# A graph network on one core: the layer-norm output y of seven row tiles by GpSimd instead of VectorE

### What is the reference?

```python
def _L2_gnn_ref(X, S, W1, W2, W3, U1_0, U1_1, U2_0, U2_1, gamma, beta):
    ...
    for s in range(STEPS):
        A = _adj_from_feats(Xa, W1, W2, W3)    # softmax rows, kept up to a sum of P_TOP
        Xf = R @ Xf
        Xa = A @ Xa
        Z = Z + (Xf @ U1s[s] + Xa @ U2s[s])
    Y = X + Z
    mu = Y.mean(axis=-1, keepdims=True)
    var = Y.var(axis=-1, keepdims=True)
    return (Y - mu) * jax.lax.rsqrt(var + LN_EPS) * gamma + beta
...
h = jnp.maximum(_layernorm(x, axis=-1), 0.0)
x = x + _L2_gnn_ref(h, adj, ...)               # x3 below
h = jnp.maximum(_layernorm(x, axis=-1), 0.0)   # h4 below
x = x + _L3_gnn_ref(h, adj, ...)
```

### What was edited?

GpSimd computes y of tiles 0 to 6, in two groups (0 to 3, then 4 to 6), each tile in three operations: (F0 - mean) * inverse deviation, times gamma, plus F1. VectorE keeps the inverse deviations (`y_scale`) and signals them. The statistics and the normalisation of x3 of tiles 0 to 3 begin after pick 9, in place of after pick 8, and the two square roots on ScalarE change places. Tiles 7 to 10 stay as they were.

```diff
@@ LATE_TURNS = range(0, 4) @@
+    Y_BY_POOL = ((0, 4), (4, 7))
@@ gpsimd, behind the search @@
+            e.wait_ge(S["gam_in"], 16)
+            e.wait_ge(S["x_back"], 16)
+            for group, (first, last) in enumerate(Y_BY_POOL):
+                e.wait_ge(S["y_scaled"], group + 1)
+                for t in range(first, last):
+                    step(e.tensor_scalar(F[0][:, t, :], F[0][:, t, :], mean_var[:, t, 0:1], lna[:, t:t + 1], ALU.subtract, ALU.mult))
+                    step(e.tensor_tensor(out=F[0][:, t, :], in0=F[0][:, t, :], in1=gamma_b, op=ALU.mult))
+                    e.tensor_tensor(out=F[0][:, t, :], in0=F[0][:, t, :], in1=F[1][:, t, :], op=ALU.add).then_inc(S["x3_ready"], 1)
             end_stage(e, 10)
@@ scalar @@
             turned(1, 8)
+            root_of(3, 4)
             root_of(4, 0)
-            root_of(3, 4)
             masks(10, NT)
             turned(1, 9)
@@ vector @@
+            def y_scale(first, last):
+                r, q, dst = root[:, first:last], rad[:, first:last], lna[:, first:last]
+                roots[0] += 1
+                e.wait_ge(S["sqrt_out"], roots[0])
+                link(e.reciprocal(dst, r))
+                link(e.tensor_tensor(out=dst, in0=dst, in1=q, op=ALU.mult))
+                link(e.tensor_tensor(out=dst, in0=dst, in1=r, op=ALU.add))
+                e.reciprocal(dst, dst).then_inc(S["y_scaled"], 1)
+
             def at_7():
-                y_end(0, 4)
+                y_scale(0, 4)
 
             def at_8():
+                y_begin(4, 7)
+
+            def at_9():
                 x3_begin(0, 4)
-                y_begin(4, 7)
-
-            def at_9():
+                y_scale(4, 7)
                 x3_end(0, 4)
-                y_end(4, 7)
```

More of the change, by code:

```diff
@@ L52, in build @@
         z_added qk_kept u_in x_spilled pick0 pick1 pick2 pick3 keep_ready gam_in beta_in x_beta
-        x3_ready x_back h4_ready h4_turned h4_copied wh_done wh_kept wa_done wa_kept scores_done scores_kept mask_sign
+        x3_ready y_scaled x_back h4_ready h4_turned h4_copied wh_done wh_kept wa_done wa_kept scores_done scores_kept mask_sign
         ed_turned ed_row wcat_in mask_done rows_out db0_in db1_in dmax_step dmax_kept ab_ready
@@ L1200, in at_7 @@
             def at_7():
-                y_end(0, 4)
+                y_scale(0, 4)
             def at_8():
-                x3_begin(0, 4)
                 y_begin(4, 7)
             def at_9():
+                x3_begin(0, 4)
+                y_scale(4, 7)
                 x3_end(0, 4)
-                y_end(4, 7)
             FINISH_Y = {6: at_6, 7: at_7, 8: at_8, 9: at_9}
```

### What did one profiled run look like?

How to read it: one execution, slowest core, us unless ns; L and a number is a source line. 1 busy time by engine, 2 the same in 40 slices (tenths; PEclk the granted TensorE clock), 3 DMA queues, 4 the chain that set the end, 5 groups by cost and what they waited for, 6 DMA issues and landing times.

```text
span 1756.7 us, 13613 instructions
## 1 busy us (share of the span) xinstructions
PE 1393.7 (79%) x3984; PEld 676.0 (38%) x3984; DVE 1444.5 (82%) x2093; ACT 1093.0 (62%) x1723; POOL 673.7 (38%) x491
## 2 busy tenths in 40 slices
PE   6999989878999541978899998698982019898796
PEld 3444445533444220563344443343541004343342
DVE  6655666369999999966999999999869979888843
ACT  3302225369999999826999999986362016575631
POOL 0000002125756556301656655620000029898830
PEclk9999999998999775989999999799986559999999
DMA  7602322100011000000201011203042010211201
GB/s 293 237 0 77 112 107 83 66 0 1 17 66 66 0 1 0 1 0 1 81 33 34 33 50 59 94 33 116 34 167 78 32 66 32 80 49 52 65 0 64
DMA packets 30143, 104.38 MB, mean 59 GB/s; under 512 B 4944, under 2 KB 5840, under 8 KB 29944
## 3 DMA queue, kind: packets, MB, share of 16 engines
q1 hardware_dynamic: 30072, 103.56, 17.1%
HBM read 97.69 MB, written 5.86 MB: 59 GB/s over the span
## 4 chain that ended last, share of the span: by engine, by line
DVE 38%; PE 35%; issue 10%; POOL 8%; ACT 6%; DMA 2%; SPq 0%; ACTq 0%; DVEq 0%; POOLq 0%
PE ps L1359 10%; DVE ps L1069 8%; POOL arena L461 7%; DVE arena L1069 7%; DVE arena L1259 7%; PE ps L1386 4%; PE ps L1433 4%; PE ps L1592 3%; DVE ps L1181 2%; PE ps L1455 2%; PE ps L1494 2%; PE ps L1403 2%; DVE arena L1325 2%; PE ps L1687 1%; DVE arena L1174 1%
## 5 line engine op out<-in xcount | busy, mean ns | idle before, releaser
L1359 PE MATMUL ps<-arena 128*128 128x512 f32 x858 | 377.7, 596 | 10.4 <-ACT arena L645 7.2
L452 POOL TENSOR_SCALAR arena<-arena 128x1 f32<-128x1 f32 x192 | 188.2, 980 | 253.4 <-ACT arena L567 252.0
L567 ACT ACTIVATE arena<-arena 128x1354 bf16<-128x1354 f32 x192 | 273.5, 1424 | 8.3 <-POOL arena L446 2.4
L1069 DVE SCALAR_TENSOR_TENSOR ps<-arena 128x1354 f32<-128x1354 f32 x168 | 273.8, 1630 | 0.6
L1069 DVE SCALAR_TENSOR_TENSOR arena<-arena 128x1354 bf16<-128x1354 f32 x168 | 272.6, 1622 | 0.4
L575 ACT ACTIVATE arena<-arena 128x1354 bf16<-128x1354 f32 x192 | 270.8, 1410 | 0.0
L1687 PE MATMUL ps<-arena 128*128 128x512 f32 x528 | 216.6, 570 | 45.9 <-ACT arena L837 27.9
L453 POOL TENSOR_SCALAR arena<-arena 128x1 f32<-128x1 f32 x192 | 238.4, 1242 | 18.6
L1359 PEld LDWEIGHTS ps<-arena 128*128 128x128 f32 x858 | 163.1, 191 | 213.2 <-issue 200.2
L461 POOL TENSOR_TENSOR arena<-arena 128x1354 f32<-128x1354 f32 x72 | 221.6, 3114 | 27.8 <-DVE arena L1325 27.8
L1455 PE MATMUL ps<-arena 128*128 128x512 f32 (+2 forms) x568 | 190.2, 486 | 16.5 <-ACT arena L653 8.7
(11 more groups left out here) (193 smaller groups left out, 1924.8 us busy)
## 6 DMA issues: line engine op xcount, KB each, us to landing
arena<-adjT_blocks SPq DMA_DIRECT2D x44, 704.0 KB, 4.1
arena<-score_rows SPq DMA_DIRECT2D x24, 677.0 KB, 4.2
arena<-adj_rows SPq DMA_DIRECT2D x22, 704.0 KB, 4.5
arena<-adjT_rows SPq DMA_DIRECT2D x22, 704.0 KB, 5.6
arena<-L_gnn_U SPq DMA_DIRECT2D x4, 1024.0 KB, 9.4
x_spill<-arena SPq DMA_DIRECT2D x1, 2816.0 KB, 9.1
arena<-x_spill SPq DMA_DIRECT2D x1, 2816.0 KB, 10.6
out<-arena SPq DMA_DIRECT2D x2, 1280.0 KB
```

The lines of the kernel that those rows point to most:

```text
L452: step(e.tensor_scalar(ge[:, c], signs[:, c], float(N), mid[:, c], ALU.add, ALU.mult))
L567: e.activation(ACT_SCRATCH[0], E[:, t, :], ACT.Sign, bias=mid[:, t:t + 1], accum_out=signs[:, t:t + 1]).then_inc(S["act_sum"], 1)
L1069: e.scalar_tensor_tensor(out=OWN_SCRATCH[passes[0] % 2], in0=E[:, t, :], scalar=mid[:, t:t + 1], in1=E[:, t, :], op0=ALU.is_gt, op1=ALU.mu ...
L1359: last = e.matmul(acc, lhs[:, k, :], rhs[:, k, :], start=(k == 0), stop=(k == NT - 1 and not last_open))
```

### How fast was the old version?

| | us |
|---|---|
| median of 3 runs | 1757.78 (1756.28 to 1757.78) |
| the profiled execution's own time | 1758.47 |
| its span in the trace | 1756.7 |
| VectorE (DVE) busy | 1444.5 (82%) |
| TensorE (PE) busy | 1393.7 (79%) |
| ScalarE (ACT) busy | 1093.0 (62%) |
| GpSimd (POOL) busy | 673.7 (38%) |

### Faster or slower?

Run time stayed within half a per cent, up by 0.27%.

| | us |
|---|---|
| median of 9 runs | 1762.52 (1759.50 to 1763.72) |
| the kernel before beside it, 9 runs | 1757.78 (1752.78 to 1759.87) |
| ratio, 95% interval | 1.0027 (1.0017 to 1.0036) |
| span of the profiled execution | 1760.6 |

The change makes the kernel slower by 4.7 us, 0.27%. The head of the page after it: VectorE has 3 us less to do than before, GpSimd 49 us more.

The account below looks back on a forecast made before the run. The prediction took VectorE as the limit where the change acts, with TensorE close behind. It summed -9.6 + 11 + 0.5, about +2 us, to 1760 us, 8 times in 10 between 1751 and 1769.

Parts of the forecast that it names:

- the slower side: Outcome of the whole kernel: more than 0.2% slower than before, chance 0.33; within 0.2% had 0.45, faster 0.22.
- What VectorE gives up, 9.6 us: y operations of tiles 0 to 6 leave VectorE between picks, all on the path: -9.6 us.
- Contention, put at 11 us: GpSimd's 22 to 26 us of y work holds VectorE up beside the picks, except in free stretches: about +11 us.
- turns: VectorE's two-SBUF-input operations and GpSimd's adds seem to alternate: VectorE's 1.56 us becomes 2.95 in the median, GpSimd's 1.26 becomes 2.00.
- Before the last normalisations GpSimd may still be at tile 6, hidden in part.: Before the last normalisations: GpSimd may still be working on tile 6, partly hidden; no size given.
- its worst case: GpSimd's one-input operation as slow as 2 us and every turn exposed: 1768 us.
- The square root of x3, put at 0.5 us: The square root of x3 is now waited for: +0.5 us.
- ScalarE's transposed copy behind pick 9 comes later, but TensorE has slack there.: Behind pick 9: ScalarE's transposed copy moves later, TensorE's slack absorbs it; nothing in the sum.

### Why was the prediction nearly right, and where it failed?

Forecast were 1760 us, with no change within 0.2% as the likeliest outcome; measured were 1762.52 us, +0.27% (0.17 to 0.36). The time lies in the range; the outcome is the slower side, which had a chance of 0.33. That the sum came so near is partly luck: it put contention too high and a wait at nothing, by 4 and 6 us.

The main cause is GpSimd's own work on y. With its operations left out, and all else of the change in place, the kernel took 0.9957 of the time before; with them, 1.0027. They cost about 0.7%, 11 to 12 us, and the change moves 9.6 us off VectorE. In the trace they cost VectorE 6.6 us of longer operations and 6.6 us of waits for GpSimd. Putting tiles 4 to 6 alone back on VectorE brought the time to 0.9995.

Times of the traces below count from VectorE's first reciprocal behind pick 7, one trace for each kernel.

**What VectorE gives up, 9.6 us.** Right, and on the path for the most part: without GpSimd's operations the statistics of x3 of tiles 4 to 6 came 9.7 us earlier, and the timed gain was 0.43% (0.27 to 0.58), 5 to 10 us.

**Contention, put at 11 us.** The mechanism was right, the size too high. In the changed kernel's trace VectorE's operations stretch by about 6.6 us (scan 2.99 to 3.94 us, one-column subtraction 0.16 to 0.93 in the mean, three times each, 5.2 us; small operations between the picks 1.4), which alone would have left 3 of the 9.6 us. The kernel before with the same operations on GpSimd, whose results nobody used, was slower by 8.4 us (0.35 to 0.61%), somewhat more; VectorE has its own y there besides. The prediction counted turns against the long operations of a pick. Of the four that read SBUF twice only the scan stretched. Otherwise it is a small operation with two inputs that is blocked, and it can then last nearly as long as GpSimd's (1.10 us for 0.16).

The Trainium skill, page "SBUF — State Buffer", section "SBUF: two separate sides", states that the port pair that VectorE and GpSimd share is an exclusive lock, held for the whole instruction against a VectorE operation with two SBUF inputs. For GpSimd's two-input operations the trace agrees: the 1.27 us operation at 1243.70 us took 2.44 beside a pick's operation that ran from 1243.44 to 1245.01. For its one-input operation it does not: from 1213.08 to 1215.16 us it ran while VectorE's two-input operation from 1214.23 took its usual 1.63 us.

**"Before the last normalisations GpSimd may still be at tile 6, hidden in part."** This is the step that failed. It stood in the text and not in the sum; VectorE waited 5.67 us there, and 0.92 us for tile 3. Two things stand behind it. The one-input operation was estimated at half to all of 1.26 us and takes 2.08, so that GpSimd has 32.3 us to do and not 22 to 26. And the turns were counted against VectorE alone: GpSimd was held up as well, and took 47.7 us for these 32.3. Tiles 4 to 6, from 1232.17 to 1252.24 us, lost 5.6 us that way and 2.5 us by the slower operation. The prediction did name 2 us for that operation, as its worst case, but its rule then gives 1768 us: it counts the one-input operation as a full turn, which it is not. The page "GPSIMD Engine Reference" of the Trainium skill, section "Engine selection", calls one-input work on GpSimd roughly line-rate and two-input work about twice slower than VectorE. For two inputs the trace comes near (1.27 us for VectorE's 0.75 on 512 columns); but the one-input operation, with two steps and two scalars per partition, is the slowest of GpSimd's three.

**The square root of x3, put at 0.5 us.** VectorE did not wait for it: the reciprocals of the next y filled the time.

The trace's account for the start of x3's statistics of tiles 4 to 6: -9.6 + 5.2 + 1.4 + 0.9 + 5.7 = +3.6 us, as measured (53.7 for 50.1). At the last x3 2.9 us of that are left, and the scores behind it take 1.75 us more at a granted clock of 0.66 for 0.78: 4.6 us, near the 4.7 between the medians.

**"ScalarE's transposed copy behind pick 9 comes later, but TensorE has slack there."** Wrong in the trace. ScalarE works in order, the square root of x3 waits for GpSimd's tile 3, and the copy and TensorE's products stand behind it: TensorE turned pick 10's rows at 51.3 us for 48.8. In the traces this chain and the wait for tile 6 are equally long: moving the copy ahead of the square root leaves the last x3 at 77.3 us, tiles 4 to 6 back on VectorE at 77.6, as in the changed kernel, and only both bring it to 74.5 (74.8 before). In the timed runs the order's price is not shown: moving the copy forward gave 1.0014 for 1.0027, 0.9995 for 0.9995 without tiles 4 to 6 on GpSimd, and 0.9950 for 0.9957 without GpSimd's operations, with intervals that overlap each time. The clock can hide such a gain: in the last of these pairs the last x3 came 3.4 us earlier, and the scores behind it took 25.53 us for 23.67 at a granted clock of 0.67 for 0.86. How often it does one trace for each kernel can't say, and that stays open, as does why tiles 4 to 6 back on VectorE, late in its trace by 2.8 us, were not slower in the timed runs.

### What carries over to other kernels?

Work moved to an idle engine is free only if that engine neither shares a resource with the busy one nor is waited for: count its operations at its own speed, add what the busy engine takes from it, see when the last one ends, and write that wait into the sum. Beside a VectorE stream with two SBUF inputs, GpSimd's elementwise work cost by contention most of what it took over (6.6 us in the trace, 8.4 us in the kernel that only added it, for 9.6). An engine that works in order passes a late input on to everything behind it in its queue; look for what stands behind a moved wait, not only for who reads its result.

### What did the runs show of the hardware that had not been expected?

GpSimd's subtract-and-multiply on 128 x 512 float32 with two scalars per partition takes 2.08 us undisturbed, longer than its two-input multiply or add of the same size (1.27 us). It seems to hold up VectorE's two-input operations for only some 0.6 us at its beginning: in the changed kernel's timeline operations on one, two and four columns beside its start last 0.60, 0.63 and 0.56 us for 0.16, and a 1.63 us operation further on in it is not stretched. VectorE's scan holds it up in turn: from 1238.89 us on it took 4.73 us, beside a scan that ran until 1241.75.

TensorE's granted clock in the scores fell from 1.0 to 0.5, from the level of 2.4 GHz to that of 1.2, behind the last products (14.5 and 14.2 us without a gap) and the first scores, but not at the same place. The windows around it of the changed kernel and then of the kernel before (us; busy us of PE, PEld, DVE, ACT, POOL; granted clock; DMA share; GB/s):

```profile
1266.59:1270.59 4.00, 3.75 (x32) 3.27 (x31) 2.57 (x8) 1.77 (x4) 0.00 (x0) 1.00 0.00 0
1270.59:1274.59 4.00, 4.00 (x24) 4.00 (x23) 3.32 (x12) 1.99 (x4) 0.00 (x0) 0.55 0.02 4
```

```profile
1271.68:1275.68 4.00, 2.37 (x21) 1.93 (x19) 2.41 (x9) 1.10 (x4) 0.00 (x0) 1.00 0.00 0
1275.68:1279.68 4.00, 3.41 (x17) 2.92 (x17) 0.00 (x0) 1.14 (x2) 0.00 (x0) 0.50 0.00 0
```

In the changed kernel it fell at about 1271 us of its span, some 4 us into the scores; in the kernel before at about 1275.7 us, over 10 us into them. What sets that moment was not tried.
